# Sixty-four graphs through four layers: a third gather column for SyncE, the lookup search by graph, and last groups of three and one

## The edit

SyncE takes three columns of each tile in place of two, and GpSimd 125. VectorE works out byte places of those rows (`place_cur`) beside the row numbers; SyncE brings them to one partition a tile ahead, loads 32 registers at once, and addresses the table as bytes. ScalarE issues the loads of groups and their stores. The search goes by graph (two turns of eight heads-halves each), and in the first group and the two last ones the lookups of the first two graphs follow their own search at once. The groups are fifteen of four, one of three and one of one. The ring has 18 buffers, and the pacing of the sums is bounded in another way.

```diff
-SIZES = [GRAPHS] * (B // GRAPHS)
+SIZES = [GRAPHS] * 15 + [3, 1]
-RING = 20
+RING = 18
-BY_SYNC = 2
+BY_SYNC = 3
-LOADS = 8
+LOADS = 32
+ROW_BYTES = 4 * 2 * P
+U8 = mybir.dt.uint8
-BEFORE_EARLY = 100
+RESERVE = 84
...
+        def at_once(gr):
+            return range(min(2, gr.size)) if gr.number == 0 or gr.size < GRAPHS else range(0)
...
@@ lookup_dve
+            for n in range(2):
+                h = HEADS - 2 + n
+                nc.vector.tensor_scalar(place_cur[:, t % GRAPHS, n], fidx[:, h, TOPK - 2:TOPK], float(h * NUM_KV),
+                                        float(ROW_BYTES), ALU.add, ALU.mult).then_inc(places_out, 1)
...
@@ search_dve (search_pe and search_act follow the same turns)
-                for b in range(8):
-                    units = [(hh * 4 + g, g, hp * 2 + hh) for g in range(GRAPHS) for hh in range(2)]
+                for n, (g, p) in enumerate(turns):
+                    units = [(hh * 4 + hp, hp * 2 + hh) for hp in range(4) for hh in range(2)]
...
+                    if p == 1:
+                        dve.wait_ge(D.sem, D.at(("top", g, p)))
+                        found(g)
...
+        table_bytes = table_d.rearrange("r d -> (r d)").bitcast(U8)
+
+        def places_sync(sp, t):
+            sp.wait_ge(places_out, 2 * (t + 1))
             for j in range(BY_SYNC):
                 _, k, h, half = row_of(BY_POOL + j)
-                c = h * TOPK + k
-                sp.dma_start(chunk(row_numbers, j), lookup_slot(idx_cur, t)[:, c:c + 1]).then_inc(numbers_in, 16)
-            sp.wait_ge(numbers_in, 16 * BY_SYNC * (t + 1))
+                src = place_cur[:, t % GRAPHS, h - (HEADS - 2), k - (TOPK - 2):k - (TOPK - 2) + 1]
+                sp.dma_start(chunk(row_places[t % 2], j), src).then_inc(places_in, 16)
+
+        def rows_sync(sp, t):
+            if t == 0:
+                places_sync(sp, t)
+            sp.wait_ge(places_in, 16 * BY_SYNC * (t + 1))
             if t >= 2:
                 sp.wait_ge(sums_done, (t - 1) * PER_TILE)
             for j in range(BY_SYNC):
                 for p0 in range(0, P, LOADS):
-                    _, rows = nc.values_load_multi_w_load_instructions(
-                        chunk(row_numbers, j)[:, p0:p0 + LOADS], engines=[mybir.EngineType.SP], min_val=0,
-                        max_val=HEADS * NUM_KV - 1, skip_runtime_bounds_check_because=
+                    if j == BY_SYNC - 1 and p0 == P - LOADS and t < B - 1:
+                        places_sync(sp, t + 1)
+                    _, places = nc.values_load_multi_w_load_instructions(
+                        chunk(row_places[t % 2], j)[:, p0:p0 + LOADS], engines=[mybir.EngineType.SP], min_val=0,
+                        max_val=(HEADS * NUM_KV - 1) * ROW_BYTES, skip_runtime_bounds_check_because=
                         "a lookup's number is a pair of key numbers under 128 each and a head number")
-                    for p, row in enumerate(rows):
-                        sp.dma_start(sync_rows[p0 + p:p0 + p + 1, t % 2, j, :], table_d[bass.ds(row, 1), :])\
-                            .then_inc(rows_full[t % 8], 16)
+                    for p, place_of_row in enumerate(places):
+                        sp.dma_start(sync_rows[p0 + p:p0 + p + 1, t % 2, j, :].bitcast(U8),
+                                     table_bytes[bass.ds(place_of_row, ROW_BYTES)].unsqueeze(0))\
+                            .then_inc(rows_full[t % 16], 16)
...
@@ pass_of
-            out += [("l1ffn", cur, late[1] if late[1:] else None)] if cur else []
             out += turn(0)
-            out += [("l2gnn", cur)] if cur else []
-            out += [("l3gnn", old)] if old else []
-            out += turn(1)
-            out += [("search", cur)] if cur else []
+            out += [("l1ffn", cur, late[1] if late[1:] else None), ("l2gnn", cur)] if cur else []
+            if cur and at_once(cur):
+                out += [("search", cur)] + turn(1)
+                out += [("l3gnn", old)] if old else []
+            else:
+                out += [("l3gnn", old)] if old else []
+                out += turn(1)
+                out += [("search", cur)] if cur else []
             out += turn(2)
             out += [("l3route", old)] if old else []
-            out += [("early", cur, old)] if cur else [("l3experts", old)]
+            if cur and not at_once(cur):
+                out += [("early", cur, old)]
+            elif old:
+                out += [("l3experts", old)]
...
@@ scalar: at the start of pass p
+                        if 3 <= p:
+                            x_store(act, groups[p - 3])
+                        if 3 <= p < len(groups):
+                            x_load(act, groups[p])
...
+                    if kind == "l2gnn" and what is not groups[-1]:
+                        adj_load(act, groups[what.number + 1])
...
@@ vector
-                    return min(looked[0] * PER_TILE, (attended[0] + 2) * PER_TILE)
+                    return min(looked[0] * PER_TILE, (attended[0] + 2) * PER_TILE + 2 * (TOPK - 1))
...
                 def fill(n):
-                    due[0] = max(min(due[0] + n * PACE, bound()), done[0])
+                    soon = started[0] * PER_TILE - (RESERVE if started[0] < B else 0)
+                    due[0] = max(min(due[0] + n * PACE, bound(), soon), done[0])
                     sums(int(due[0]))
...
+                        def found(g):
+                            if g in now:
+                                started[0] += 1
+                                numbers_dve(dve, ch, slice(g, g + 1))
+                                lookup_dve(dve, ch, fill, what.first + g)
+                                weights_dve(dve, ch, what.first + g)
+                                looked[0] += 1
+                            elif now and g == what.size - 1:
+                                numbers_dve(dve, ch, slice(len(now), what.size))
```

More of the change, by code:

```diff
@@ L114, in build @@
         b2 = b2_all[0:8, :]
-        row_numbers = b2_all[32:33, 0:BY_SYNC * P].bitcast(U32)
+        row_places = [b2_all[p0:p0 + 1, 0:BY_SYNC * P].bitcast(U32) for p0 in (32, 64)]
         ident = sb("ident", [P, P])
@@ L148, in build @@
         idx_cur = sb("idx_cur", [P, GRAPHS * PER_TILE], U32)
+        place_cur = sb("place_cur", [P, GRAPHS, 2, 2], U32)
         wgt_cur = sb("wgt_cur", [P, GRAPHS * PER_TILE])
@@ L204, in build @@
         sums_done = sem("sums_done")
-        numbers_in = sem("numbers_in")
-        rows_full = [sem(f"rows_full{k}") for k in range(8)]
+        places_out = sem("places_out")
+        places_in = sem("places_in")
+        rows_full = [sem(f"rows_full{k}") for k in range(16)]
         stage_sems, stage_counts = {}, {}
@@ L401, in weights_dve, with numbers_dve @@
             ch.link(nc.vector.tensor_tensor(w, w, total.unsqueeze(2).to_broadcast([P, HEADS, TOPK]), ALU.mult))
-        def numbers_dve(dve, gr):
-            Pe, A, D = lookup_numbers[gr.number]
-            g = slice(0, gr.size)
+        def numbers_dve(dve, ch, g):
             nc.vector.tensor_copy(placef[:, g, 0], place[:, g, 0])
[L408 to L413, removed]
+            ch.link(nc.vector.tensor_scalar(placef[:, g, 1], place[:, g, 1], float(NUM_KEYS), None, ALU.mult))
         def stages_of(gr):
@@ L441, in stages_of @@
                        [*LN_D, "s", "p", "x"])
[L442 to L445, removed]
+            turns = [(g, p) for g in range(GRAPHS) for p in range(2)]
+            PK = steps("search", [*LN_P, *[n for b in turns for n in (("q", *b), ("sim", *b, 0), ("sim", *b, 1))]],
+                       [*LN_A, *[n for b in turns for n in (("q", *b), ("sim", *b))]],
+                       [*LN_D, *[("top", *b) for b in turns]])
             G3 = steps("l3gnn", [*LN_P, "agg", "h0", "h1", "y"], [*LN_A, "h0", "h1"], [*LN_D, "h", "x"])
@@ L1056, in l2gnn_dve @@
                 dve.wait_ge(D.sem, D.at("x"))
-            qpk = [tmp[0], tmp[1]]
             def search_pe(pe):
@@ L1066, in search_pe, with search_act @@
                 pe.wait_ge(A.sem, A.at("xnT"))
[L1068 to L1071, removed]
-                for b in range(8):
[L1075 to L1080, removed]
+                for n, (g, p) in enumerate(turns):
+                    if n >= 2:
+                        pe.wait_ge(A.sem, A.at(("q", *turns[n - 2])))
+                    for hp in range(4):
+                        ins = mm(chunk(banks[n % 2], hp), chunk(W("pkq"), 4 * p + hp), tok(xq, g), True, True)
+                    ins.then_inc(Pe.sem, 1)
+                    pe.wait_ge(A.sem, A.at(("q", g, p)))
+                    if n >= 1:
+                        pe.wait_ge(A.sem, A.at(("sim", *turns[n - 1])))
+                    for hp in range(4):
                         for hh in range(2):
                             part = slice(hh * DK, (hh + 1) * DK)
-                            ins = mm(chunk(ps[2 + hh], g), tok(qpk[b % 2], g)[part, :],
-                                     chunk(W("keys"), b)[part, :], True, True)
```

(126 more changed lines are left out.)

## What the kernel has to compute

```python
def _pk(x, Wq_pk, pk_keys):                       # P=2, HEADS=8, 128 keys, top 16
    q = (x @ Wq_pk).reshape(b, n, P, HEADS, DIM_KEY).transpose(2, 0, 1, 3, 4)
    sim = jnp.einsum('pbnhd,pkhd->pbnhk', q, pk_keys)
    scores, idx = jax.lax.top_k(sim, PK_TOPK)
    index = (idx[0][..., :, None] + (idx[1] * NUM_KEYS)[..., None, :]).reshape(b, n, HEADS, 256)
    score = (scores[0][..., :, None] + scores[1][..., None, :]).reshape(b, n, HEADS, 256)
    final_scores, pk_idx = jax.lax.top_k(score, FINAL_TOPK)
    return jax.nn.softmax(final_scores, axis=-1), jnp.take_along_axis(index, pk_idx, axis=-1)
...
ind = indices + offsets[None, None, :, None]      # head * 128 * 128
k = jnp.einsum('bnhk,bnhkd->bnhd', kv_scores, keys_table[ind])
v = jnp.einsum('bnhk,bnhkd->bnhd', kv_scores, values_table[ind])
sim = jnp.where(causal, jnp.einsum('bihd,bjhd->bhij', q, k), neg)
out = jnp.einsum('bhij,bjhd->bhid', jax.nn.softmax(sim, axis=-1), v)
return out.transpose(0, 2, 1, 3).reshape(b, n, HEADS * DIM) @ Wo
...
x = x + _L0_gnn_ref(...); x = x + _L0_ffn_ref(...); x = x + _L1_gnn_ref(...); x = x + _L1_ffn_ref(...)
x = x + _L2_gnn_ref(...); x = x + _L2_ffn_ref(...)     # _pk and the above
x = x + _L3_gnn_ref(...); x = x + _L3_ffn_ref(...)
```

## The kernel as it stood

| | before |
|---|---|
| time of the profiled execution | 10557.78 us |
| its span | 10555.1 us |
| GpSimd busy | 7665.6 us (73%) |
| VectorE busy | 7642.6 us (72%) |
| TensorE matmul busy | 5002.5 us (47%) |
| ScalarE busy | 2329.8 us (22%) |
| gathers by GpSimd | 8064 |
| rows fetched by SyncE | 16384 |
| GpSimd's wait for the first indices | 318.9 us |
| SyncE's waits for a group's last layer ahead of its store | 1223.7 us over 15 waits |

### Profiler output for the unedited kernel

How to read it: one execution, slowest core, us unless ns; L and a number is a source line. 1 busy time by engine, 2 the same in 40 slices (tenths; PEclk the granted TensorE clock), 3 DMA queues, 4 the chain that set the end, 5 groups by cost and what they waited for, 6 DMA issues and landing times. The chain is left out here.

```text
span 10555.1 us, 145390 instructions
## 1 busy us (share of the span) xinstructions
PE 5002.5 (47%) x21440; PEld 3402.5 (32%) x21440; DVE 7642.6 (72%) x28299; ACT 2329.8 (22%) x4364; POOL 7665.6 (73%) x8077
## 2 busy tenths in 40 slices
PE   6434445364544535445364444645545364554306
PEld 3222233242333323333243332423333242332204
DVE  3877687777778777787776877777787776877644
ACT  2211222122222212222122222212212122222102
POOL 0577777777777777777777777777777777777774
PEclk7656667576766767666676666767667676666657
DMA  1233333333333333333333333333333333333332
GB/s 51 83 107 109 107 109 107 108 109 108 110 107 107 110 108 110 107 107 110 108 110 107 109 107 108 109 108 110 107 107 110 108 110 107 110 107 107 107 107 64
DMA packets 465159, 1108.60 MB, mean 105 GB/s; under 512 B 164665, under 2 KB 205761, under 8 KB 463810
## 3 DMA queue, kind: packets, MB, share of 16 engines
q0 software_dynamic: 387072, 1057.48, 34.7%
q1 hardware_dynamic: 77122, 41.83, 1.5%
HBM read 1094.46 MB, written 4.19 MB: 104 GB/s over the span
## 5 line engine op out<-in xcount | busy, mean ns | idle before, releaser
L1197 POOL DMA_INDIRECT ring<-in_table_dram,idx_cur x8064 | 7663.7, 950 | 2776.3 <-issue 1864.6
L1240 DVE SCALAR_TENSOR_TENSOR ps<-ring,wgt_cur,ps 128x256 f32<-128x256 f32 x7168 | 3211.6, 484 | 1793.2 <-DMA ring<-in_table_dram,idx_cur 1744.9
L313 PE MATMUL ps<-wbig,tmps 128*128 128x128 f32 (+1 forms) x8832 | 1267.9, 325 | 1020.6 <-ACT tmps L1094 802.7
L313 PEld LDWEIGHTS ps<-wbig,tmps 128*128 128x128 f32 (+1 forms) x8832 | 1208.3, 236 | 1620.1 <-ACT tmps L1094 983.2
L313 PE MATMUL ps<-xq,wbig 128*128 128x128 f32 (+1 forms) x1280 | 473.3, 543 | 984.4 <-DVE place L1126 596.2
L479 PE MATMUL ps<-ident,xn 128*128 128x128 f32 x512 | 141.4, 431 | 1232.1 <-DVE xn L460 1232.1
L313 PE MATMUL ps<-xnT,wbig 128*128 128x512 f32 (+2 forms) x992 | 681.7, 785 | 44.8 <-ACT xnT L473 32.4
L654 ACT ACTIVATE tmps<-ps,cols 128x512 f32<-128x512 f32 x608 | 417.8, 687 | 1129.8 <-PE ps L313 1129.8
L313 PEld LDWEIGHTS ps<-xq,wbig 128*128 128x128 f32 x1280 | 276.0, 315 | 1031.8 <-DVE place L1126 600.6
L665 DVE SCALAR_TENSOR_TENSOR x<-ps,sml,x 128x128 f32<-128x128 f32 x1408 | 395.3, 343 | 142.5 <-PE ps L313 130.3
L479 PEld LDWEIGHTS ps<-ident,xn 128*128 128x128 f32 x512 | 90.7, 215 | 1263.3 <-DVE xn L460 1259.1
(11 more groups left out here) (242 smaller groups left out, 9020.4 us busy)
## 6 DMA issues: line engine op xcount, KB each, us to landing
sync_rows<-in_table_dram SPq DMA_DIRECT2D x16384, 1.0 KB
ring<-in_table_dram,idx_cur POOLq DMA_INDIRECT x8064
wbig<-in_wbig_dram SPq DMA_DIRECT2D x1, 10027.0 KB, 29.5
x<-in_x_dram SPq DMA_DIRECT2D x16, 256.0 KB, 3.1
adj_row<-in_adj_dram SPq DMA_DIRECT2D x16, 256.0 KB, 4.1
out_dram<-x SPq DMA_DIRECT2D x16, 256.0 KB, 2.7
b_all<-idx_cur SPq DMA_DIRECT2D x128, 0.5 KB
wbig<-in_wbig_dram SPq DMA_DIRECT2D x1, 1793.5 KB
```

The lines of the kernel that those rows point to most:

```text
L313: return nc.tensor.matmul(out, lhsT, rhs, start=start, stop=stop, skip_group_check=True)
L1197: pool.indirect_dma_start(ring[:, g % RING, :], None, table_d, bass.IndirectOffsetOnAxis(lookup_slot(idx_cur, t)[:, c:c + 1], 0))\
L1240: nc.vector.scalar_tensor_tensor(acc, row, w, acc, ALU.mult, ALU.add)\
```

## Expected

GpSimd was taken to bound the kernel wherever it gathers, provided SyncE keeps up. From 10570 us, minus 80 (fewer gathers), 58 (earlier start) and 48 (shorter tail), plus 15 of waits, gave about 10400 us, range 10350 to 10580.

## On the chip

New time over old: 0.985, so faster.

The changed kernel takes 10416.5 us, the median of four runs (10406.5 to 10419.8), against 10572.3 us for the kernel before (four runs, 10564.7 to 10579.0). The ratio is 0.985, with a 95% interval of 0.9838 to 0.9862: 156 us or 1.5% faster. The profiled executions, from which the traces are, were 15 and 10 us shorter than these medians; their spans are 10555.1 and 10404.7 us, 150.4 apart.

What follows compares the result with a forecast made beforehand.

Steps and rivals of the forecast that it cites:

- The start: Before the first gather: with the search by graphs, the first gather comes near 264 us, 58 us earlier.
- the tail: Behind the last gather: one graph left, not four, so an estimated 65 us for 113, 48 less.
- GpSimd's gathers bound the middle: Between first and last gather: GpSimd is the bound, so 64 gathers fewer at 1.255 us each save 80 us.
- Waits from a smaller ring and one more pass: Counted against the gain: two ring buffers fewer and one more pass may add 10 to 30 us; 15 summed.
- the step: Among GpSimd's gathers: 0.30 us of each gather's 1.255 us, beside 0.95 of instruction.
- SyncE just keeps up: Condition on SyncE's row DMAs: 384 rows a tile take 145 to 155 us, within the 156 us of 125 gathers.
- the way to a slower kernel that the prediction named: Arithmetic stays or long loads cost more: SyncE needs 167 us a tile, about 11020 us; chance of slower 0.19.

## Review

### Why the prediction was nearly right, and which of its terms was not

The kernel is 1.5% faster because GpSimd, which issues gathers back to back at 1.25 us each, has 64 of them fewer, starts 62 us earlier, and leaves 55 us less work behind its last gather. The prediction named these three savings, 80 + 58 + 48 us, took 15 us of new waits off, and forecast 10400 us in a range of 10350 to 10580; measured were 10416.5. The start and the tail brought 11 us more than forecast, and the waits took 32 us more. These errors cancel in part, which is luck.

- **GpSimd's gathers bound the middle.** Right. With one column given back to GpSimd (126 gathers a tile) the kernel took 10497.4 us, 81 more, where 64 gathers at 1.255 us are 80. VectorE, though busy for 74% of the span, sets nothing here outside one gap in the first pass: from 4000 to 9000 us it waits 895 us for gathered rows.
- **The start, forecast 58 us earlier.** Right: the first gather starts at 259.9 us in place of 321.7, 61.8 earlier. With the search done by graphs, two turns of it and one lookup suffice for the first gather; with the first lookups put back behind the whole search it started at 321.8.
- **The tail, forecast 65 us in place of 113.** Right in kind, its gain somewhat undersized: the tail is 58.1. With sixteen groups of four it was 119.4, and the kernel took 10481.0 us. Where the last layer's experts kept TensorE in the ending chain for some 61 us for four graphs, they take about 21 for one. Beside the kernel before, the tail gains 55 us and not 61: with the same four graphs at the end its tail was 113.3, at a granted clock of 0.84 where the run with sixteen groups had 0.79.
- **Waits from a smaller ring and one more pass, forecast 10 to 30 us, 15 in the sum.** This is the term that was mis-sized, and its cause was another. The middle shrank by 33 us in place of 80, so 47 us were given back. Of these, 38.9 are one gap of GpSimd in the first pass, at 808 to 847 us, and about 6 a mean gather of 951 ns for 950, which may be no more than the spread between executions (952 in three other runs). The forecast counted some 40 us of waits in the kernel before, but no wait there, the first aside, is over 0.3 us; the 40 us are the step, 0.305 us and not 0.30. The changed kernel shows no wait from the smaller ring or the extra pass but this one: apart from the first gather's wait and this gap, the idle time ahead of a gather is 0.305 us in both kernels.
- **What the gap is.** The pacing of the sums has no term in the prediction. The new rule keeps the sums 84 short of the lookups that have been started, as a reserve for the next lookup. In the first pass four lookups have been started, so VectorE stops at sum 512 - 84 = 428; with the ring of 18 buffers GpSimd stops 18 columns further on. The trace shows exactly this: 428 sums and 437 gathers, three tiles of 125 and 62 of the fourth, lie before the gap. By the same count a ring of 20 would have moved the stop by two gathers, 2.5 us; this is an estimate, no run has the larger ring. The early first gather brings GpSimd to that point before the search and one attention are over, and no sum was made from 800 to 840 us. With the first lookups left behind the whole search, the first gather was at 322 us, the gap was gone, and the kernel took 10444.0 us: of the 62 us of early start only 27 arrive at the end. With 40 sums held back in place of 84 in that pass alone, 31 sums fell into the stretch that had none, the gap of 39 became waits of 6 and 12 us, and the median was 10402.3 us. That last difference in time is within the uncertainty of the runs; GpSimd's idle time fell by 17 us.
- **SyncE just keeps up.** Right, and it is the condition of the whole gain. The forecast was 145 to 155 us a tile against 156 of GpSimd; measured were 153.6 against 157 (125 gathers at 1.256), so some 3.4 us to spare. Behind its first tile SyncE waited 14 times, 171 us in all, for the places of a lookup, and from 4000 to 9000 us VectorE never waited for a row of SyncE. Two sizes in this sum were off and cancelled in part: the row takes 0.32 us (forecast 0.35), 11 us a tile less, since the 37 ns of register arithmetic and its gap are gone; a load of 32 registers takes 2.1 us, 25 us a tile for twelve, where the forecast left 11 to 21. The other 5 us of a tile are the three DMAs of the next places and gaps.
- **The two edits that SyncE needs.** With row numbers in the registers in place of byte places the arithmetic came back, a tile took 188.4 us, and the kernel 12369.8. With byte places but loads of eight a tile took 169.0 us, and the kernel 11147.7. So the way to a slower kernel that the prediction named, SyncE as the bound, is real. Its price, 167 us a tile and 11020 us, was too low: it has twelve loads at the 0.8 us of a load of eight, but twelve loads of 32 take 25 us, and loads of eight would be 48 in number, 38 us. A third part of the change, the loads and stores of groups moved from SyncE to ScalarE, was not run alone. In the kernel before SyncE waited 1223.7 us ahead of stores, and now it has about 64 x 3.4 = 218 us to spare; part of the 1223.7 may be time that it had over anyway, so whether the gain needs this part too is not shown.

The Trainium skill, "DMA: Bandwidth & Descriptors", section "Latency and other measured facts", gives a floor of about 600 ns for a tensor load. These traces agree: the shortest load of eight took 683 ns and the median 0.78 us. The same page of the Trainium skill, section "Rules for kernel authors", says that spreading DMAs over the issuing engines brings no bandwidth and only saves sequencer issue time; here it is issue time alone that was gained, as the bytes moved are the same (1108.60 and 1108.75 MB).

### What to carry to other kernels

Where one engine's queue issues back to back, count its instructions and the time before its first and behind its last one: here these three account for all 150 us, while the busy shares of the engines hardly moved. Work given to a second issuer is free only up to the pace of the first, and that pace must be summed per tile from the issuer's own instructions: 153.6 us against 157 is a gain, 169 a loss of 5%. A start made earlier is worth only what the next buffer limit lets through; ask where the engine that now runs ahead will be stopped.

### What the runs showed of the hardware that was not expected

A register load costs less per register when it is long: 0.78 us for eight and 2.12 us for 32, 0.098 and 0.066 us a register. A line through these two is 0.33 us for the load and 0.056 us for each register; no other length was run. SyncE's issue of a one-row DMA took 0.225 us whether the table was addressed as rows or as bytes, but the row numbers cost 0.09 us more per row, of which only 37 ns are the FUSED_REGOPS itself.
